# Attention loads in twelve transfers, mixture weights on the sync engine, turns inside the up projection, and a quantising pass shared with GpSimd

## What was changed

The scratch becomes a plain [parts, Q or K, 256 channels, 512 tokens], the host no longer permutes the weights, and a step is loaded by twelve transfers (one for each slot of Q and of K, 16 rows of four 1 KB pieces) where it was six. The mixture's weights are issued by the sync engine at step 12 of a1 where ScalarE issued them at step 1. In f0u the turn of batch b + 1 stands after the sixth of the twelve projections of batch b. In f0q ten conversions to int16 (eight of the up side, two of the gate side) go to GpSimd, three up chunks to ScalarE ahead of the second half, one stays on VectorE; the up integers are written over their own chunk; a sigmoid waits for its own chunk's integers only. A one-element Sqrt and a one-element Sigmoid are issued on ScalarE ahead of their waits.

```diff
@@ -398,7 +398,7 @@
     tri = sparse or causal
     row, col = attention_slots(sparse, tri)
     last_rows = max(u for key, u in row.items() if key[0] == "max")
-    scratch = nc.dram_tensor(f"{name}_scratch", [B, 3, 2, NG, D, GH, T], BF16, kind="Internal").ap()
+    scratch = nc.dram_tensor(f"{name}_scratch", [B, 3, 2, C, T], BF16, kind="Internal").ap()
     twice = pre == "affine"
     sems = ["var", "sd", "sd2", "v2", "dve", "pre", "hb", "hsd", "hm", "hall", "wq", "wb", "xn", "hi", "mid", "lo", "wr0", "wr1", "wr2", "wr3", "ld0", "ld1", "ld2", "ld3",
             "zero", "sel", "pool", "ks", "st", "ex", "sc", "mx", "nmd", "rp", "vs", "ov", "of", "msk", "g"]
@@ -475,26 +475,24 @@
             if load_here:
                 w.load(sp)
 
+            slots = [(0, 0), (0, 1), (1, 0), (0, 2), (2, 0), (1, 1)]
+
             def load(x):
-
                 if x.g == 0:
                     for i in range(4):
                         sp.wait_ge(wr[i], 48 * (x.b + 1))
-                for dst, q in ((qs, 0), (ks, 1)):
-                    for slot, first, count in ((0, 0, 3), (3, 1 - q, 2), (5, 2 * (1 - q), 1)):
-                        to = dst[x.g][D * slot:D * (slot + count), :]
-                        part = scratch[x.b, first:first + 1, q, x.g] if q == 0 else scratch[x.b, first:first + count, q, x.g]
-                        part = part.rearrange("m d h n -> m d (h n)")
-                        if q == 0:
-                            part = part.to_broadcast([count, D, GH * T])
-                        sp.dma_start(to, part).then_inc(ld[x.g], 16)
+                for slot, (a_, b_) in enumerate(slots):
+                    for dst, q, m in ((qs, 0, a_), (ks, 1, b_)):
+                        part = scratch[x.b, m, q, x.g * GH * D:(x.g + 1) * GH * D]
+                        sp.dma_start(copy_rows(dst[x.g][D * slot:D * slot + D, :], T),
+                                     part.rearrange("(h d) n -> d h n", d=D)).then_inc(ld[x.g], 16)
 
             def store(b, m):
                 u = 4 * b + m
                 for n, buf, sem in ((0, hi, s["hi"]), (1, mid, s["mid"]), (2, lo, s["lo"])):
                     sp.wait_ge(sem, u + 1)
-                    to = scratch[b, n, m // 2, 2 * (m % 2):2 * (m % 2) + 2].rearrange("g d h n -> (g d h) n")
-                    sp.dma_start(to, buf[u % 4]).then_inc(wr[u % 4], 16)
+                    sp.dma_start(scratch[b, n, m // 2, m % 2 * P:(m % 2 + 1) * P, :], buf[u % 4]
+                                 ).then_inc(wr[u % 4], 16)
 
             for m in range(4):
                 store(0, m)
@@ -515,6 +513,8 @@
                 if x_.g == 3 and x_.b + 2 < B:
                     for m in range(1, 4):
                         store(x_.b + 2, m)
+                if n + 4 == CORE_STEPS and more is not None:
+                    more.load(sp)
 
         @s.block.tensor
         def _(pe):
@@ -731,7 +731,7 @@
                 x, t = step((TPB * n + kt + LEAD) // TPB), (kt + LEAD) % TPB
                 if x is not None:
                     if t == 0 and j == 0:
-                        pe.wait_ge(ld[x.g], 96 * (x.b + 1))
+                        pe.wait_ge(ld[x.g], 192 * x.b + 192)
                     rows(x, t, j)
 
             x_transposes(0, 0)
@@ -1221,8 +1221,6 @@
             rows_out(Step(0))
             for n in range(CORE_STEPS):
                 before, x_, after = step(n - 1), Step(n), step(n + 1)
-                if n == 1 and more is not None:
-                    more.load(act)
                 for kt in range(TPB):
                     if 4 * n + kt >= 2:
 
@@ -1246,8 +1244,8 @@
             sums_out(Step(CORE_STEPS - 1))
             att_copy(B - 1, 1)
             if then is not None:
-                for b in range(B):
-                    act.wait_ge(s["hb"], b + 1)
+                nc.scalar.activation(s["warm"][:, :], c.eps[:, 0:1], ACT.Sqrt)
+                act.wait_ge(s["hb"], B)
                 nc.scalar.activation(s["hstt"][:, 0:NT], then.mv[:, :].rearrange("p (t s) -> p t s", s=2)[:, :, 1], ACT.Sqrt,
                                      bias=c.eps[:, 0:1]).then_inc(s["hsd"], 1)
 
@@ -1560,13 +1558,18 @@
 
                 @s.block.scalar
                 def _(act):
-                    for b in range(B):
+                    def turned(b):
                         for a in range(2):
                             act.wait_ge(s["tr"], 2 * b + a + 1)
                             nc.scalar.copy(copy_rows(xf[b % 2], T)[:, :, a * 256:(a + 1) * 256],
                                            copy_rows(s.ps[:, a, :], 256)).then_inc(s["xf"], 1)
+
+                    turned(0)
+                    for b in range(B):
                         for m in range(2 * FT):
                             n = 2 * FT * b + m
+                            if m == FT + 3 and b + 1 < B:
+                                turned(b + 1)
                             act.wait_ge(s["gu"], n + 1)
                             at = slice((m // 2) * N + b * T, (m // 2) * N + (b + 1) * T)
                             if m % 2 == 0:
@@ -1591,11 +1594,11 @@
                             last.then_inc(s["tr"], 1)
                     turn(0)
                     for b in range(B):
-                        if b + 1 < B:
-                            turn(b + 1)
                         pe.wait_ge(s["xf"], 2 * b + 2)
                         for m in range(2 * FT):
                             n = 2 * FT * b + m
+                            if m == FT and b + 1 < B:
+                                turn(b + 1)
                             if n >= 6:
                                 pe.wait_ge(s["ev"], n - 5)
                             wt = (w.gate, w.up)[m % 2]
@@ -1608,36 +1611,76 @@
             W = 1024
             NW = FT * N // W
             Gi = big.enter_context(nc.sbuf_tensor("f0_Gi", [P, FT * N], I16))
-            with stage(k, "f0q", ["dve", "sc", "gi", "ga", "sig", "sq", "g2", "ua", "ua_act", "g3", "o", "m", "all"],
+            with stage(k, "f0q", ["dve", "sc", "gi", "gia", "gp", "ga", "sig", "sq", "g2", "ua", "ua_act", "ua_dve", "g3", "o", "m", "all"],
                        [("sigb", 2 * W, F32), ("sqb", 2 * W, U16), ("gab", 2 * W, I16), ("mx", NW, F32),
-                        ("mo", NW, F32), ("m1", 2, F32)]) as s:
+                        ("mo", NW, F32), ("m1", 2, F32), ("warm", 1, F32)]) as s:
                 def part(v, n):
                     return v[:, n * W:(n + 1) * W]
 
-                gate_by_act, up_by_act = (5, 9), (3, 5, 7, 9)
+                def up_integers(n):
+                    return part(U, n).bitcast(I16)[:, 0:W]
+
+                gate_by_act, gate_by_pool, up_by_act, up_by_vector = (5, 9), (10, 11), (8, 9, 10), (11,)
+
+                def integers_made(eng, n):
+                    if n in gate_by_act:
+                        eng.wait_ge(s["gia"], gate_by_act.index(n) + 1)
+                    elif n in gate_by_pool:
+                        eng.wait_ge(s["gp"], gate_by_pool.index(n) + 1)
+                    else:
+                        eng.wait_ge(s["gi"], n + 1 - len([m for m in gate_by_act if m < n]))
+
+                def up_made(eng, n):
+                    if n in up_by_act:
+                        eng.wait_ge(s["ua_act"], up_by_act.index(n) + 1)
+                    elif n in up_by_vector:
+                        eng.wait_ge(s["ua_dve"], up_by_vector.index(n) + 1)
+                    else:
+                        eng.wait_ge(s["ua"], n + 1)
 
                 @s.block.gpsimd
                 def _(pool):
                     clear_retired(k, pool)
-                    for i, m in enumerate(("maxs", "maxo")):
+                    pool.wait_ge(s["sc"], 1)
+
+                    def gate(n):
+                        nc.gpsimd.tensor_scalar(part(Gi, n), part(G, n), col["rg"], None, ALU.mult).then_inc(s["gp"], 1)
+
+                    def up(n):
+                        nc.gpsimd.tensor_scalar(up_integers(n), part(U, n), col["ru"], None, ALU.mult).then_inc(s["ua"], 1)
+
+                    pool.wait_ge(s["sc"], 2)
+                    for n in range(2):
+                        up(n)
+                    for n in gate_by_pool:
+                        gate(n)
+                    def largest(i, m):
                         pool.wait_ge(s["m"], i + 1)
                         nc.gpsimd.partition_all_reduce(col[m], s["m1"][:, i:i + 1], P, bass.bass_isa.ReduceOp.max
                                                        ).then_inc(s["all"], 1)
+
+                    for n in range(2, up_by_act[0]):
+                        up(n)
+                    pool.wait_ge(s["ua"], up_by_act[0])
+                    largest(0, "maxs")
+                    largest(1, "maxo")
 
                 @s.block.vector
                 def _(dve):
                     ch = Chain(dve, s["dve"])
                     scale(ch, "maxg", col["sx"], "sg", "rg")
+                    dve.sem_inc(s["sc"], 1)
+
+                    def gate_integers(n):
```

(66 more changed lines are left out.)

## The computation

```python
# L0_attn: top-k sparse attention, 16 heads of 16, over x of shape (4, 512, 256)
logits = jnp.einsum('bhtd,bhtkd->bhtk', q, sparse_k) * scale
probs = jax.nn.softmax(logits, axis=-1)
...
def act_qdq(x):                      # L0_ffn
    qmax = 2.0 ** (ACT_BITS - 1) - 1.0
    scale = jnp.maximum(jnp.max(jnp.abs(x)) / qmax, 1e-12)
    return jnp.clip(jnp.round(x / scale), -qmax - 1.0, qmax) * scale
...
x = act_qdq(x)
up = act_qdq(x @ lpbq_dequant(w_up).T)
gate = act_qdq(x @ lpbq_dequant(w_gate).T)
sig = fixed_qdq_u16(jax.nn.sigmoid(gate))
gate = act_qdq(gate * sig)
o = act_qdq(gate * up)
return o @ lpbq_dequant(w_down).T
...
h = _L0_tok_ref(x, L0_tok_weight, L0_tok_weighted_sum)
h = h + _L0_attn_ref(_layernorm(h, axis=-1), ...)   # attention "a0", sparse
h = h + _L0_ffn_ref(_layernorm(h, axis=-1), ...)    # quantised FFN "f0"
h = h + _L1_attn_ref(_layernorm(h, axis=-1), ...)   # attention "a1", full
h = h + _L1_ffn_ref(_layernorm(h, axis=-1), ...)    # mixture "m"
h = h + _L2_attn_ref(...); h = h + _L2_ffn_ref(...)
h = h + _L3_attn_ref(_layernorm(h, axis=-1), ...)   # attention "a3", causal
```

## The kernel as it stood

| | before |
|---|---|
| median of three runs | 2301.85 us |
| profiled execution, its own time | 2302.82 us |
| its span | 2301.1 us |
| TensorE matmul (PE) busy | 1851.4 us, 80% |
| VectorE (DVE) busy | 1468.9 us, 64% |
| ScalarE (ACT) busy | 857.6 us, 37% |
| GpSimd (POOL) busy | 276.4 us, 12% |
| DMA queue of the sync engine | 49872 packets, 76.59 MB |
| DMA queue of ScalarE | 4020 packets, 6.84 MB |

### One profiled run, no edit

How to read it: one execution, slowest core, us unless ns; L and a number is a source line. 1 busy time by engine, 2 the same in 40 slices (tenths; PEclk the granted TensorE clock), 3 DMA queues, 4 the chain that set the end, 5 groups by cost and what they waited for, 6 DMA issues and landing times. The chain is left out here.

```text
span 2301.1 us, 24366 instructions
## 1 busy us (share of the span) xinstructions
PE 1851.4 (80%) x8480; PEld 1020.7 (44%) x8548; DVE 1468.9 (64%) x2778; ACT 857.6 (37%) x1516; POOL 276.4 (12%) x354
## 2 busy tenths in 40 slices
PE   7689999681388899948999978668855899899798
PEld 6434445330352333324445645436632454444365
DVE  5477776435857677558876374478853676479814
ACT  1245545245525566611211123311132556532232
POOL 2002112000001112111000000000001445200100
PEclk9889999796697999969999989979986999899899
DMA  6122210000014221000000010000014221000000
GB/s 210 40 85 72 69 47 21 1 0 0 9 59 153 74 72 53 15 0 0 1 0 1 1 55 0 0 19 1 1 48 122 72 79 58 1 1 0 1 10 28
DMA packets 54012, 84.97 MB, mean 37 GB/s; under 512 B 6517, under 2 KB 39811, under 8 KB 53636
## 3 DMA queue, kind: packets, MB, share of 16 engines
q1 hardware_dynamic: 49872, 76.59, 10.1%
q10 hardware_dynamic: 4020, 6.84, 1.0%
HBM read 62.44 MB, written 20.97 MB: 36 GB/s over the span
## 5 line engine op out<-in xcount | busy, mean ns | idle before, releaser
L1235 ACT ACTIVATE a_pt<-a_ps 128x512 f32<-128x512 f32 (+1 forms) x608 | 327.9, 579 | 300.6 <-PE a_ps L661 144.9
L966 DVE TENSOR_REDUCE a_nmf<-a_ps 128x2 f32<-128x1024 f32 (+2 forms) x224 | 253.9, 1146 | 130.6 <-PE a_ps L647 74.8
L644 PE MATMUL a_ps<-a_ks_,a_qs 96*128 96x512 bf16 (+3 forms) x768 | 258.9, 350 | 67.8 <-DMA a_ks_<-a_scratch 28.2
L661 PE MATMUL a_ps<-a_qs,a_ks_ 128*128 128x512 bf16 (+3 forms) x711 | 231.2, 332 | 20.3 <-ACT a_pt L1235 17.2
L2036 PE MATMUL m_r_ps<-m_wq,m_r_xfb 128*128 128x512 f32 x384 | 179.5, 614 | 5.5 <-DVE m_r_prod L2373 5.5
L682 PE MATMUL a_ps<-a_pt,a_vsb 128*32 128x512 f32 (+3 forms) x1536 | 165.7, 504 | 7.4 <-POOL a_pt L1292 4.4
L661 PEld LDWEIGHTS a_ps<-a_qs,a_ks_ 128*128 128x128 bf16 x768 | 75.6, 99 | 198.8 <-ACT a_pt L1235 100.7
L1285 POOL COPY a_qs<-a_mrow 32x2048 bf16<-32x2048 bf16 x48 | 91.5, 1907 | 558.9 <-ACT a_mrow L1171 558.8
L956 DVE CUSTOM_DVE_ANT_0 a_ps<-a_ps,a_maskb 128x128 f32<-128x128 f32 (+3 forms) x256 | 118.8, 520 | 37.2 <-PE a_ps L644 28.6
L644 PEld LDWEIGHTS a_ps<-a_ks_,a_qs 96*128 96x128 bf16 x768 | 76.1, 101 | 142.3 <-DVE a_nmf L966 38.9
L3061 PE MATMUL i_s_ps<-i_s_xfb,i_wx 128*128 128x512 f32 x256 | 116.2, 597 | 0.0
(11 more groups left out here) (476 smaller groups left out, 3514.5 us busy)
## 6 DMA issues: line engine op xcount, KB each, us to landing
a_qs<-a_scratch SPq DMA_DIRECT2D x48, 192.0 KB
a_ks_<-a_scratch SPq DMA_DIRECT2D x48, 192.0 KB
a_scratch<-a_hib SPq DMA_DIRECT2D x48, 128.0 KB, 2.2
a_scratch<-a_midb SPq DMA_DIRECT2D x48, 128.0 KB, 2.2
a_scratch<-a_lob SPq DMA_DIRECT2D x48, 128.0 KB, 3.5
a_qs<-a_scratch SPq DMA_DIRECT2D x48, 128.0 KB
a_ks_<-a_scratch SPq DMA_DIRECT2D x48, 128.0 KB
tok_x1b<-in_xT SPq DMA_DIRECT2D x2, 2048.0 KB, 9.3
```

The costliest lines, as they stand in the source:

```text
L644: mm = nc.tensor.matmul(s.ps[:, bank, o:o + W], qs[x.g][0:R, j * T + t * P:j * T + (t + 1) * P], ks[x.g][0:R, j * T:j * T + W], start=True ...
L661: mm = nc.tensor.matmul(s.ps[:, bank, o:o + W], ks[x.g][:, j * T + kt * P:j * T + (kt + 1) * P], qs[x.g][:, j * T + q0:(j + 1) * T], start ...
L966: nc.vector.tensor_reduce(nm[x.par][:, first:first + n_], scores, AX.X, ALU.max).then_inc(s["mx"], 1)
L1235: nc.scalar.activation(to, copy_rows(s.ps[:, bank, 0:heads * (T - q0)], T - q0), ACT.Exp).then_inc(s["ex"], 1)
```

## Expected

Bounds: VectorE/ScalarE hand-overs in quantising, TensorE waiting for turned tokens in the up projection and for an attention's first loads. Sum -16 - 13 - 5 - 1 + 6 = -29 us, giving 2273 us, range 2259 to 2290 (8 in 10).

## On the chip

Faster: a run takes 3.1% less time than it did.

The kernel after takes 2230.2 us (median of four runs, 2224.38 to 2238.63) where the kernel before took 2301.62 us in the same comparison: a ratio of 0.9686, 95% interval 0.9646 to 0.9726, 71 us faster. The forecast was 2273 us with a range down to 2259, so the gain is two and a half times the one forecast.

The account below looks back on a forecast made before the run.

Parts of the forecast that it names:

- more issues and smaller pieces: Twelve-transfer loads on the sync engine: slack in steady steps, but at the starts 6 us added to the 28.2 us.
- late weights: Mixture weights out of the way of the loads in the second attention: gain of about 5 of the 28.2 us.
- quantising pass: Feed-forward quantising pass, 70 us before: 52 us expected, 18 less, minus 2 us for VectorE; gain 16 us.
- first half: Quantising pass: twelve chunks and eight conversions of some 0.7 us make 31 us.
- A conversion on GpSimd: Quantising pass: estimated 1.7 us each from 420 ns for 256 columns, 17 us for ten, running beside the pass.
- what this does to VectorE: Quantising pass: 2 us taken off the gain for what the ten GpSimd conversions do to VectorE.
- up projection: Up projection: 10 us of TensorE's waiting for turned tokens goes, plus some 3 us of slowed TensorE; gain 13 us.
- early table loads: Table loads issued early: gain 1 us.

## Afterwards

### Why the prediction was wrong

The prediction had 2273 us, 29 us of gain; measured were 2230.2 us, 71 us of gain. The direction was right, the size was not: the measured time lies 29 us below the range.

**The main cause is the form of the loads, and there the prediction had the wrong sign.** A step's loads, six transfers before, are twelve after. The prediction said that more issues and smaller pieces would add 6 us to the 28.2 us that TensorE waits for loads. Measured: those waits fell to 2.1 us. With the loads alone changed to twelve transfers of 16 rows the kernel before took 2263.2 us, 38 us less; with its six transfers cut into twelve of the old form (3 x 16, 2 x 16 and 16 rows) it took 2293.8 us, only 8 us less, and the waits stayed at 27.5 us. Pieces of 4 KB instead of 1 KB made 3 us of difference in the changed kernel, with overlapping intervals. The busy share of the DMA engines shows how: behind a step's loads in the first attention it was still 0.07 for the old form, 12 to 14 us after the first issue, and at 0.00 some 8 us after it for the new one; up to the last record of a DMA engine at their semaphore the loads of a step took 14.3 us there, and 8.4 us in the new form. The failed step was to price the loads by the number of their issues and the size of their pieces, and never to ask how many engines work on one. The issues did take longer, 5.5 us a step where it was 4.1, but TensorE waited less all the same. The share of 0.13 to 0.37 stood in the trace of before. The Trainium skill, page "DMA: Bandwidth & Descriptors", section "Why a DMA increments its semaphore by 16 and not by 1", says that such a transfer uses the largest number of engines up to 16 that divides the slowest dimension of both sides that isn't 1, the lowest-numbered ones. By that rule the old transfers of 3 x 16 and 2 x 16 rows get 3 and 2 engines, always the same first ones, and those of 16 rows get 16. The runs agree with it: 38 us gained where the form changed, 8 us where only the number did, and a tail of 0.19, 0.13 and 0.07 of sixteen engines. The records of DMA engines at a load's semaphore agree too: 46 a step before, 92 with the six transfers cut in two, 192 with twelve of 16 rows. 3 + 2 + 16 for Q and the same for K make 42; that the other four are one for each of the four transfers on fewer than 16 engines is inferred. So few engines are not a matter of the broadcast alone, by which Q is read and K is not: with 16 engines for each transfer of K there would be at least 69. Which engines worked isn't seen in the trace.

**The late weights were priced from one half of their effect.** The weights of a later stage are issued late by the sync engine where ScalarE issued them early. The prediction gave this 5 us, for loads in the second attention that come late behind the mixture's weights, and there it was right: with the late weights alone that attention took 348.1 us instead of 353.5. It took no account of the third attention, where the same call issues nine transfers of the last stages' weights from ScalarE: one issue held ScalarE for 12.62 us, no exponential was made for 17.5 us, and TensorE waited 16.6 us. Alone in the kernel before, the late weights brought 24.6 us. With the early weights put back in the changed kernel it took 12 us more, less than 24.6 since the hold-up is only 6.8 us once the loads are fast. The two gains overlap, so they may not be added: 38 us for the loads, 12 us for the weights behind them, and 22 us in the feed-forward stages by the traces (15.8, 5.2 and 0.8) make the 72 us.

**The quantising pass gave 5.2 us in the profile where 16 were forecast.** Two sizes were off. The pass makes integers of the gate side, multiplies and takes a maximum (first half), then does so with the up side (second half). A conversion on GpSimd was taken as 1.7 us, scaled from a select of 256 columns of 420 ns; it took 2.85 to 3.79 us. And 2 us were allowed for what this does to VectorE: its product took 1.8 to 2.1 us instead of 1.23 and its conversions up to 1.27 instead of 0.75 in almost all of the first half, and the first maximum waited 3.8 us for GpSimd. So the first half took 43 us where 31 were forecast. With no conversion on GpSimd the first half took 32 us, the pass 61.3 us instead of 71.4, and the kernel 2221.32 us. So what else the change does in this pass (a sigmoid waits for its own chunk only, ScalarE converts three up chunks ahead of the second half) is worth 15 us, and GpSimd takes 10 us of it away again. That the 15 us are close to the 16 forecast is chance, as the forecast counted on GpSimd's help.

**The up projection was right.** There the turn of the next tokens was moved into the middle of the projections. Forecast were 13 us for waits and slowed clock behind the waits; the stage is 15.8 us shorter, the waits for turned tokens fell from 21.4 to 9.9 us (the first one stays), and the clock agrees: from 480 to 486 us it was granted 0.50, the 1.2 GHz level, in the kernel before, right behind an idle time of TensorE of 4.7 us, and 1.00, the 2.4 GHz level, in the changed one. The early table loads were forecast at 1 us; everything ahead of the up projection became 0.8 us shorter, within the 6 us by which this part scattered over the eight profiles, so the 1 us is not shown.

What stays open: the third attention took 278.2, 281.6 and 285.7 us in three profiles of kernels that are the same in it but for the size of the pieces, so a few us of each difference there may be chance. The stages behind that attention became 4.2 us shorter without a known cause; they took 304.9, 305.0 and 308.0 us in the same three profiles, so most of this may be chance too. Whether the weights had to move to another engine, or only to a later step, was not tried.

### What to carry to other kernels

Before a transfer is priced, look at how its outermost dimension divides and at the busy share of the DMA engines while it is in flight: here 0.07 to 0.37 behind a step's loads went with transfers that were spread over too few engines, and twelve rightly formed transfers beat six larger ones. Follow a helper that issues transfers to every place that it is called from, and look at what a compute engine does not do while it issues. Work given to GpSimd is not free for VectorE; take its time from a run of the same operation, and look at who waits when GpSimd changes from one kind of work to the other.

### What the runs showed of the hardware

- Loads of which most were written as 3 x 16 and 2 x 16 rows left most of the DMA engines idle (share 0.07 to 0.37), loads written as 16 rows did so much less (0.49 to 0.61 in the middle of a step's loads), at the same bytes. In the first attention the loads of a step took 14.3 us from the first issue to the last record of a DMA engine at their semaphore, and 8.4 us as transfers of 16 rows.
- An issue can hold the issuing engine. ScalarE stood for 12.62 us in one issue in the kernel before, and for 2.70 us in the same issue with the loads well spread. The kernel before, in 2 us stretches of that hold-up (start and end us, length, busy time of PE, PEld, DVE, ACT and POOL, then granted clock, DMA share, GB/s):

```profile
1764.00:1766.00 2.00, 0.00 (x0) 0.00 (x0) 0.00 (x0) 0.00 (x0) 0.00 (x0) 0.99 0.96 224
1766.00:1768.00 2.00, 0.00 (x0) 0.00 (x0) 0.00 (x0) 0.00 (x0) 0.00 (x0) 0.50 0.98 250
...
1772.00:1774.00 2.00, 0.00 (x0) 0.00 (x0) 0.00 (x0) 0.00 (x0) 0.00 (x0) 0.50 0.75 211
1774.00:1776.00 2.00, 0.00 (x0) 0.00 (x0) 0.00 (x0) 0.00 (x0) 0.00 (x0) 0.50 0.28 93
```

  All compute engines are idle, the DMA engines are full for most of it, and the granted TensorE clock falls from 0.99 to 0.50 (2.4 to 1.2 GHz) in the second of these rows. It stays at 0.50 until 1782 us, while TensorE's next products start at 1778.39, so the wait is paid once more in slower products behind it.
- GpSimd needed 5.96 us from its last conversion to the next reduction over partitions, and 5.6 us from the release of its first conversion (516.9 us) to its start, where with no conversion on GpSimd the same reduction started 0.2 us after its release. The Trainium skill, page "GPSIMD Engine Reference", section "Instruction dispatch", gives about 6 us, 5.95 us measured, for loading the code of a kernel on its first call. The trace agrees in size, but the reduction had run before in this kernel (at 513.39 us), and that it is this load was not tried.
- VectorE and GpSimd slowed each other without one shutting the other out: VectorE began a product at 543.90 us and ended it at 545.78, 1.88 us, inside a conversion of GpSimd that ran from 543.16 to 546.43, and so it was with the product beside each of the ten conversions. The two went in step: behind the first, of 2.85 us, a conversion took 3.25 or 3.27 us where VectorE had two operations for its chunk, and 3.79 us where it had three. The Trainium skill, page "SBUF — State Buffer", section "SBUF: two separate sides", calls the port that the two share a lock that is held for a whole instruction. The measured times differ from that, and they decide here: a product held back to the end of the conversion would have ended behind it, and none of the ten did. Spans of GpSimd are rough in the profile, and how the two share the port is not shown.
